# Attention of a gated transformer stack: two banks for side products with a fixed schedule, scaled q and k, division by tile, joint turns and projections

## The chip, the cores and the metric

The kernel runs on one core of a Trainium2 chip as one program. The metric is the device time in microseconds of that core. TensorE is PE in the profile (its weight loads PEld), VectorE is DVE, ScalarE is ACT, GpSimd is POOL and SyncE is SP.

## The reference

Sixteen sequences of 256 tokens, 256 wide, pass through eight stages on one resident x. Five of them hold attention, and they are what the change touches. Each normalises rows, projects to q, k and v for 16 heads, and projects the result back. In a0 (stage 0, context of 77 keys, additive mask), a1 (stage 1, causal self-attention over 256 keys with rotary q and k) and a4 (stage 4, 77 keys, scores clipped to 100 and masked) a head has 16 columns. In a2 (stage 2, 77 keys) and a6 (stage 6, 77 keys, one k and v shared by all heads) it has 64. The core of all of them, here the causal one:

```python
q = (x @ wq).reshape(B, S, HEADS, HEAD_DIM).transpose(0, 2, 1, 3)
scores = jnp.einsum("bhqd,bhkd->bhqk", q, k) * HEAD_DIM ** -0.5
attn = jax.nn.softmax(jnp.where(causal, -jnp.inf, scores), axis=-1)
out = jnp.einsum("bhqk,bhkd->bhqd", attn, v)
return out.transpose(0, 2, 1, 3).reshape(B, S, EMBED) @ wo
```

Between them lie two expert stages, a gated feed-forward and two linear stages, which stay as they are.

## The kernel before

Float32 matrices are split into a high and a low float16 part, and `three_products` (L408) makes each product of three float16 matmuls. `Attention` (L416) holds the plan of a stage and `attention` (L466) writes it out for each engine. A batch is one sequence: two query tiles of 128 rows. Its heads are cut into units, 8 a batch, or 12 in the causal stage: a unit is four blocks of scores in one PSUM bank (four heads, or two heads by two key tiles).

`over_steps` (L96) writes the same schedule for every engine: one step per unit, functions called in a fixed order in each step, work of the batches before and behind interleaved; the first two and last two batches are written out and the middle is a loop of two batches a turn. Engines run their streams in order and meet only in semaphores.

In step s TensorE does the scores of unit s+1 (banks 0 and 1), the float32 transposes of the probabilities of unit s-1 (banks 2 and 3, L699), a front job, the products with v of unit s-2 (banks 4 and 5), and an output job. ScalarE does the exponentials of unit s (L842), empties the front job, and takes the high float16 part of the transposed probabilities (`a_pT_hi`, L831). VectorE does the maxima of unit s+1 (L945), for the division of unit s-3 a reciprocal (L954) and a product (L972), between them the shift, which is the maximum times minus the scale (L962), then the low parts of the front job, and of the probabilities (`a_pT_lo`, L981).

The front jobs prepare the next batch: transposing the normalised x ("xT"; `a_xn`, L1018), projecting q, k and v, and in the narrow stages (16 columns a head) transposing stacks of float16 parts ("qT0", "qT1", "kT"; L791; emptied at L889 to L893 by ScalarE and at L1033 by VectorE). All of them use bank 6, one after the other: each waits on `f_free` until the one before is emptied. The output jobs use bank 7 and the semaphore `o_free`: for each query tile the transposes of the divided rows (`a_o`, L732) and then the projection and its addition to x or h (L1001, L1005, L1009). In a1 GpSimd turns q and k by the rotary tables (L613 to L625). During a0 and part of a2 GpSimd also splits expert weights (L331 to L334).

The plan of front jobs before, as (job, step):

```python
if self.dh == 16:
    self.fronts = [("xT", -8), ("q", -6.5), ("kv", -5), ("qT0", -4), ("qT1", -3), ("kT", -2)]
elif self.shared_kv:
    self.fronts = [("xT", -7), ("q0", -6), ("q1", -5), ("q2", -4), ("q3", -3), ("kv", -2)]
```

Of the kernel before, what the change touches and what calls it, by code (L numbers as in the profile page):

```python
# [415 lines left out]
class Attention:  # L416
# [6 lines left out]
    def __init__(self, tag, kind, weights, gate=None, shared_kv=False, add_mask=None, clip_mask=None,  # L423
# [4 lines left out]
        self.dh = 64 if kind == "cross64" else 16  # L428
# [3 lines left out]
        self.scale = self.dh ** -0.5 / (W_SCALE * W_SCALE)  # L432

        if self.causal:
            self.units = [(0, h, 4, [0]) for h in (0, 1, 8, 9)]
            self.units += [(1, h, 2, [0, 1]) for h in (0, 1, 4, 5, 8, 9, 12, 13)]
            self.fronts = [("xT", -12), ("q", -11), ("k", -10), ("v", -9),
                           ("qT0", -6), ("qT1", -5), ("kT0", -4), ("kT1", -3)]  # L440
        else:
            self.units = [(t, h, 4, [0]) for t in range(2) for h in (0, 1, 8, 9)]
            if self.dh == 16:
# [8 lines left out]
        self.q_and_k = len(self.fronts) - (2 if self.dh == 64 and not self.shared_kv else 0)  # L452
        self.nu = len(self.units)
        self.nf = len(self.fronts)

        self.o_chunks = HEADS * self.dh // P
        parts = max(1, self.o_chunks // 4)
        self.outs = []
        for t in range(2):
            last = max(i for i, u in enumerate(self.units) if u[0] == t)  # L460
            self.outs += [("turn", t, k, last + 4 + k) for k in range(parts)]
            self.outs += [("project", t, 0, last + 4 + parts)]
        self.no = len(self.outs)


def attention(nc, c, a, next_weights, experts=None):  # L466
# [7 lines left out]
    dh, kw, nu, nf, no, units = a.dh, a.kw, a.nu, a.nf, a.no, a.units  # L474
    nkt = a.key_tiles
    wide = a.kind == "cross64"
    v_heads = 1 if a.shared_kv else HEADS
    with ExitStack() as ctx:
# [8 lines left out]
        k_chunks = 1 if a.shared_kv else HEADS // 2  # L487
        qt = [[sb(f"qT_{p}{i}", [P, HEADS // 2, SEQ], F16) for p in q_parts] for i in range(2)]
# [65 lines left out]
        if a.causal:  # L554
            both = ["xT", "v"]
# [6 lines left out]
        def turned_w(m):  # L562

            return (m + 7) // 8 * 8
# [100 lines left out]
        def _(pe):  # L665
# [3 lines left out]
            def scores(b, s):  # L669
# [6 lines left out]
                if u == 0:  # L676
                    wait(pe, f_free, b.count(nf, a.q_and_k))
# [1819 lines left out]
```

## Time and profile before

| | us |
|---|---|
| median of 3 runs | 4363.4 |
| lowest and highest | 4359.96, 4381.35 |
| span of the profiled execution | 4380.5 |
| TensorE busy in it (76%) | 3323.1 |
| VectorE busy (64%) | 2813.7 |
| ScalarE busy (43%) | 1894.7 |
| GpSimd busy (26%) | 1143.1 |

The times of a view are counted from the first instruction of the span. The profiled execution is one of its own; its span lies 17 us over the median. A matmul's duration holds its pipeline's length, so matmuls behind each other overlap, and their cost is read from start to start. The granted clock is a share of 2.4 GHz; 0.5 is 1.2 GHz. An idle time stands in brackets behind a row, with what ended it.

### The profile page before, as it was taken

Reading aid. Unit: us, or ns where it says so; the run is one execution under the profiler, and the core shown is the slowest. Engines: PE = TensorE matmul, PEld = TensorE weight load, DVE = VectorE, ACT = ScalarE, POOL = GpSimd, SP = SyncE. Lnnn points to the kernel's source line nnn. Section 1 sums busy time; section 2 is a strip of 40 time slices with the busy share of each in tenths; the row PEclk is TensorE's granted clock in tenths of the full one; section 3 lists DMA queues with packets and bytes.
Section 4 is the critical chain, followed back from the end, with each engine's and each line's share of the span. In section 5 each row is a group of like instructions: output and inputs, shape, how many; then the busy total and the mean of one; then the engine's idle time right before and its main releaser. Section 6 shows DMA issues by size and latency. Waiting matters only on the chain. (4 is left out here: it accounts for less than half of the span.)

```text
span 4380.5 us, 98635 instructions
## 1 busy us (share of the span) xinstructions
PE 3323.1 (76%) x34694; PEld 2626.5 (60%) x34694; DVE 2813.7 (64%) x7732; ACT 1894.7 (43%) x5306; POOL 1143.1 (26%) x1081
## 2 busy tenths in 40 slices
PE   4999599999349999479999249994127459998994
PEld 3666366766228888467778126662026348887883
DVE  4777476666674555467666767886673367775556
ACT  2656376666213344145555026762002136664331
POOL 6880232221324444486000200003004250000000
PEclk8767698777569999799999557775559769999997
DMA  3440000000327777443000000002015510000001
GB/s 113 145 144 15 1 2 0 0 0 1 99 83 212 228 232 224 133 131 103 2 2 2 13 3 5 3 2 87 15 48 170 140 30 1 0 0 4 0 0 41
DMA packets 149198, 266.47 MB, mean 61 GB/s; under 512 B 14414, under 2 KB 98190, under 8 KB 148990
## 3 DMA queue, kind: packets, MB, share of 16 engines
q1 hardware_dynamic: 123246, 221.12, 15.6%
q0 software_dynamic: 25744, 42.45, 4.6%
q8 instruction: 145, 2.38, 0.2%
q14 instruction: 63, 0.52, 0.0%
HBM read 195.89 MB, written 67.63 MB: 60 GB/s over the span
## 5 line engine op out<-in xcount | busy, mean ns | idle before, releaser
L981 DVE TENSOR_TENSOR a_pT_lo<-bank,a_pT_hi 77x512 f16<-77x512 f32 (+1 forms) x704 | 479.3, 681 | 168.5 <-ACT a_pT_hi L831 165.9
L842 ACT ACTIVATE a_exp<-bank,a_shift 128x77 f32<-128x77 f32 (+1 forms) x2048 | 554.7, 357 | 43.7 <-DVE a_shift L962 41.6
L699 PE MATMUL bank<-ident,a_exp 128*77 128x128 f32 (+1 forms) x2816 | 534.8, 320 | 0.0
L831 ACT CAST a_pT_hi<-bank 77x512 f16<-77x512 f32 (+1 forms) x704 | 412.5, 586 | 77.8 <-PE bank L699 75.3
L699 PEld LDWEIGHTS bank<-ident,a_exp 128*77 128x77 f32 (+1 forms) x2816 | 356.6, 166 | 39.0 <-issue 4.0
L391 POOL TENSOR_TENSOR norm_tmp<-mean_var,consts 128x32 f32<-128x32 f32 x8 | 1.9, 235 | 1387.9 <-DVEq L370 1387.9
L411 PE MATMUL bank<-a_v_hi,a_pT_hi 77*128 77x17 f16 (+2 forms) x2816 | 312.9, 184 | 50.1 <-DVE a_pT_lo L981 45.4
L945 DVE TENSOR_REDUCE a_top<-bank 128x4 f32<-128x308 f32 (+2 forms) x576 | 310.4, 539 | 26.0 <-PE bank L689 12.9
L411 PEld LDWEIGHTS bank<-a_v_hi,a_pT_hi 77*128 77x128 f16 (+1 forms) x2816 | 255.2, 101 | 97.6 <-DVE a_pT_lo L981 78.5
L413 PE MATMUL bank<-a_v_hi,a_pT_lo 77*128 77x17 f16 (+2 forms) x2816 | 303.2, 181 | 0.0
L412 PE MATMUL bank<-a_v_lo,a_pT_hi 77*128 77x17 f16 (+2 forms) x2816 | 303.1, 181 | 0.0
L1621 ACT ACTIVATE m_silu<-bank 128x256 f32<-128x256 f32 x304 | 116.5, 383 | 387.2 <-PE bank L413 381.9
L1511 POOL DMA_INDIRECT m_rows_to_add_to<-m_y,m_to_rows x112 | 186.0, 1661 | 369.0 <-DMA m_rows_to_add_to<-m_y,m_to_rows 214.2
L1654 DVE SCALAR_TENSOR_TENSOR m_prod<-bank,m_silu 128x256 f32<-128x256 f32 x304 | 128.6, 423 | 224.8 <-ACT m_silu L1621 224.6
L412 PEld LDWEIGHTS bank<-a_v_lo,a_pT_hi 77*128 77x128 f16 (+1 forms) x2816 | 251.7, 101 | 12.8
L413 PEld LDWEIGHTS bank<-a_v_hi,a_pT_lo 77*128 77x128 f16 (+1 forms) x2816 | 244.1, 98 | 0.0
L687 PE MATMUL bank<-a_kT_stack,a_qT_stack 64*128 64x77 f16 (+1 forms) x1792 | 235.4, 231 | 8.9 <-ACT a_kT_stack L893 7.9
L766 PE MATMUL bank<-ident,a_xn 128*128 128x128 f32 x320 | 71.9, 367 | 187.8 <-DVE a_xn L1018 187.4
L411 PE MATMUL bank<-m_xT_hi,h_resident 128*128 128x256 f16 x736 | 206.6, 281 | 6.1 <-DMA h_resident<-l0e_split 3.5
L411 PE MATMUL bank<-weights,a_oT_hi 128*128 128x256 f16 x704 | 205.5, 292 | 6.3 <-DVE a_oT_lo L992 6.3
L413 PE MATMUL bank<-m_xT_hi,h_resident 128*128 128x256 f16 x736 | 206.7, 281 | 0.0
L412 PE MATMUL bank<-m_xT_lo,h_resident 128*128 128x256 f16 x736 | 206.5, 281 | 0.0
(424 smaller groups left out, 10710.7 us busy)
## 6 DMA issues: line engine op xcount, KB each, us to landing
h_resident<-l0e_split SPq DMA_DIRECT2D x20, 1536.0 KB, 6.9
weights<-l0e_split SPq DMA_DIRECT2D x20, 1536.0 KB, 6.5
w_stage<-in_w_l0e SPq DMA_DIRECT2D x72, 256.0 KB, 2.9
l0e_split<-expert_split SPq DMA_DIRECT2D x72, 256.0 KB, 2.5
h_resident<-l2e_split SPq DMA_DIRECT2D x16, 1024.0 KB, 5.6
h_resident<-l0e_split SPq DMA_DIRECT2D x20, 768.0 KB, 4.7
weights<-l0e_split SPq DMA_DIRECT2D x20, 768.0 KB, 4.7
w_stage<-in_w_l2e SPq DMA_DIRECT2D x48, 256.0 KB, 2.9
```

Source lines behind the costliest of these rows:

```text
L411: nc.tensor.matmul(out, ah, bh, start=first, stop=False)
L412: nc.tensor.matmul(out, ah, bl, start=False, stop=False)
L413: return nc.tensor.matmul(out, al, bh, start=False, stop=last)
L687: last = nc.tensor.matmul(out, qp[0], kp[0], start=True, stop=not diagonal)
L699: last = nc.tensor.transpose(c.bank[2 + u % 2][0:kw, blk * P:(blk + 1) * P], e[u % 2][:, blk * kw:(blk + 1) * kw], c.ident[:])
L831: nc.scalar.copy(pt[u % 2][0][0:kw, :], c.bank[2 + u % 2][0:kw, :]).then_inc(p_hi, 1)
L842: last = nc.scalar.activation(e[s % 2][:, i * w:(i + 1) * w], src[:, i * w:(i + 1) * w], ACT.Exp, bias=shift[:, s % 2, i:i + 1], scale=a.s ...
L945: nc.vector.tensor_reduce(top[:, u % 2, 0:nh], src, AX.X, ALU.max).then_inc(top_done, 1)
L981: nc.vector.tensor_tensor(pt[u % 2][1][0:kw, :], c.bank[2 + u % 2][0:kw, :], pt[u % 2][0][0:kw, :], ALU.subtract).then_inc(p_lo, 1)
L1511: nc.gpsimd.indirect_dma_start(out=r.total_rows, out_offset=bass.IndirectOffsetOnAxis(ap=to_rows[b.off % 2][:, t:t + 1], axis=0), in_=y[b. ...
L1621: nc.scalar.activation(silu[ring(b, s)][:], c.bank[ring(b, s)][:, 0:SEQ], ACT.Silu, scale=1.0 / W_SCALE).then_inc(silu_done, 1)
L1654: nc.vector.scalar_tensor_tensor(out=prod[ring(b, s)][:], in0=c.bank[ring(b, s)][:, SEQ:2 * SEQ], scalar=1.0 / W_SCALE, in1=silu[ring(b, s ...
```

## The change

- Side jobs. Front and output jobs become one list `jobs` of (job, bank, step), each with its own semaphores `full`, `hi` and `done`. Bank 6 is served between transposes and products with v, bank 7 behind these; ScalarE and VectorE empty bank 6 at the end of the same step, bank 7 in the next one. A job waits for the job before it in its bank (`before`) and for what it reads.
- Scale. ScalarE writes q times 2^-5 and k times the rest of the scale, so the scores need no factor; the maximum is written negated by the reduction and the shift operation is gone. VectorE's low parts take the factor in one operation.
- Division. In the narrow stages the products with v of all 16 heads of a tile lie in one bank (4 or 5), with one reciprocal and one product a tile. The wide stages divide by unit as before, both operations next to each other.
- Joint turns. In the narrow stages one job transposes both tiles' rows and one projects both. In the wide stages each tile still has two turns and one projection.
- Emptying of turned stacks. kT and kT0 go from ScalarE to VectorE, and VectorE copies them as float32 words; ScalarE writes two copies of q or k in one operation.

```diff
-                self.fronts = [("xT", -8), ("q", -6.5), ("kv", -5), ("qT0", -4), ("qT1", -3), ("kT", -2)]
+                self.jobs = [("xT", 6, -8), ("q", 6, -6), ("qT0", 6, -4), ("qT1", 6, -1),
+                             ("kv", 7, -7), ("kT", 7, -3), ("turn", 7, 11), ("proj", 7, 14)]
             elif self.shared_kv:
-                self.fronts = [("xT", -7), ("q0", -6), ("q1", -5), ("q2", -4), ("q3", -3), ("kv", -2)]
+                self.jobs = [("kv", 6, -6), ("q1", 6, -5), ("q2", 6, -2), ("turn00", 6, 5), ("turn01", 6, 7), ("turn10", 6, 9),
+                             ("xT", 7, -7), ("q0", 7, -6), ("q3", 7, -1), ("proj0", 7, 8), ("turn11", 7, 11), ("proj1", 7, 12)]
             else:
-                self.fronts = [("xT", -8), ("q0", -7), ("q1", -6), ("q2", -5), ("q3", -4), ("k0", -3),
-                               ("k1", -2.5), ("v0", -2), ("v1", -1)]
+                self.jobs = [("xT", 6, -8), ("q0", 6, -6), ("q1", 6, -5), ("q3", 6, -2), ("turn00", 6, 5), ("turn01", 6, 7),
+                             ("turn10", 6, 9), ("k0", 7, -6), ("q2", 7, -3), ("k1", 7, -2), ("v0", 7, -1), ("v1", 7, 1),
+                             ("proj0", 7, 8), ("turn11", 7, 11), ("proj1", 7, 12)]
...
-            self.fronts = [("xT", -12), ("q", -11), ("k", -10), ("v", -9),
-                           ("qT0", -6), ("qT1", -5), ("kT0", -4), ("kT1", -3)]
+            self.jobs = [("xT", 6, -14), ("q", 6, -12), ("k", 6, -11), ("qT0", 6, -6), ("qT1", 6, -4),
+                         ("v", 7, -11), ("kT0", 7, -4), ("kT1", 7, -3), ("turn", 7, 15), ("proj", 7, 17)]
...
+            def side_job(b, s, bank):
+                for what, of, at in a.jobs:
+                    if of != bank or at != s:
                         continue
-                    wait(pe, f_free, b.count(nf, n))
+                    ready = a.before(what, b)
+                    if ready is not None:
+                        wait(pe, done[ready[0]], b.count(1, ready[1] + 1))
...
-            over_steps(pe, nu, (scores, early_front, turn_probs, front, times_v, output))
+            over_steps(pe, nu, (scores, turn_probs, early, times_v, late))
...
-            over_steps(act, nu, (exps, early_front, front, probs_hi, output))
+            over_steps(act, nu, (exps, late, stacks, probs_hi, early) if a.causal else (exps, late, probs_hi, early))
...
+                wait(dve, exp_done, b.count(nu, u - 1))
...
-                nc.vector.tensor_reduce(top[:, u % 2, 0:nh], src, AX.X, ALU.max).then_inc(top_done, 1)
...
-                nc.vector.tensor_scalar(shift[:, u % 2, 0:nh], top[:, u % 2, 0:nh], -a.scale, None,
-                                        ALU.mult).then_inc(shift_done, 1)
+                nc.vector.tensor_reduce(shift[:, u % 2, 0:nh], src, AX.X, ALU.max, negate=True).then_inc(top_done, 1)
...
+                    t = a.last_unit.index(s - 3)
+                    nh, bank, part, n, heads = HEADS, c.bank[4 + t], t, t, slice(0, HEADS)
...
+                nc.vector.reciprocal(rden[:, part, 0:nh], sums[:, :, dh]).then_inc(rden_done, 1)
+                dve.wait_ge(rden_done, b.count(norms, n + 1))
...
+                    elif what == "kT":
+                        dve.wait_ge(full[what], b.count(1, 1))
+                        last = nc.vector.tensor_copy(flat(kt[par][0][:].bitcast(F32)), src[:, 0:8 * kc // 2])
...
-            over_steps(dve, nu, (maxima, reciprocals, shifts, normalise, early_front, front, probs_lo, output, clip_bounds))
+            over_steps(dve, nu, (maxima, late, normed_rows, divide, probs_lo, early, clip_bounds))
```

## Rows read from the trace of the kernel before

**Rows 1.** The page's part 2: granted TensorE clock in 40 slices of 109.5 us.

```profile
PEclk8767698777569999799999557775559769999997
```

**Rows 2.** Stretch, its us; busy PE, PEld, DVE, ACT, POOL; clock; DMA share, GB/s: five stages.

```profile
50.00:486.00 436.00, 376.16 (x3744) 271.40 (x3744) 314.38 (x896) 256.54 (x800) 246.67 (x238) 0.73 0.30 90
500.00:1112.00 612.00, 556.88 (x5760) 410.65 (x5760) 400.78 (x1168) 386.81 (x912) 165.18 (x177) 0.78 0.00 1
1868.00:2425.00 557.00, 506.33 (x6428) 413.64 (x6429) 369.70 (x911) 285.28 (x849) 154.06 (x146) 0.95 0.16 47
2580.00:2993.00 413.00, 368.14 (x3744) 266.80 (x3744) 319.02 (x979) 274.52 (x800) 0.23 (x2) 0.74 0.01 3
3540.00:3998.00 458.00, 424.78 (x5630) 365.65 (x5631) 347.03 (x895) 268.57 (x833) 45.89 (x48) 0.95 0.03 8
```

**Rows 3.** The same view: single batches, groups of four, and parts of one batch.

```profile
2770.90:2797.20 26.30, 24.51 (x236) 17.64 (x236) 19.71 (x61) 17.16 (x51) 0.00 (x0) 0.69 0.01 3
2797.20:2819.10 21.90, 19.92 (x234) 14.79 (x234) 19.76 (x61) 16.83 (x50) 0.00 (x0) 0.89 0.02 4
226.00:338.70 112.70, 101.56 (x932) 73.39 (x932) 83.52 (x210) 63.87 (x200) 99.37 (x94) 0.64 0.47 142
338.70:428.30 89.60, 84.49 (x937) 62.73 (x936) 63.56 (x208) 63.63 (x200) 0.00 (x0) 0.83 0.01 3
813.40:827.10 13.70, 13.70 (x87) 9.77 (x87) 7.82 (x23) 6.00 (x18) 3.89 (x4) 0.50 0.00 0
840.80:844.20 3.40, 3.40 (x34) 2.71 (x34) 2.59 (x9) 1.64 (x4) 0.00 (x0) 0.51 0.00 0
813.40:851.00 37.60, 35.41 (x362) 26.24 (x361) 25.18 (x75) 24.23 (x58) 10.11 (x10) 0.77 0.00 0
2152.80:2190.70 37.90, 33.91 (x404) 28.02 (x402) 22.13 (x58) 17.68 (x54) 0.00 (x0) 0.86 0.01 2
2190.70:2221.70 31.00, 30.23 (x404) 25.02 (x402) 21.83 (x58) 17.63 (x54) 0.00 (x0) 1.00 0.01 3
3831.20:3857.20 26.00, 25.48 (x357) 22.19 (x354) 20.52 (x57) 16.59 (x53) 0.00 (x0) 1.00 0.00 0
```

**Rows 4.** Timeline of TensorE in a6 (start us, us); group starts alone.

```profile
3812.65 0.21 PE L411 MATMUL bank<-a_kT_hi,a_qT_hi 64*128 64x77 f16 x1
...
3813.17 0.66 PE L699 MATMUL bank<-ident,a_exp 128*77 128x128 f32 x4
...
3813.67 0.27 PE L411 MATMUL bank<-a_xT_hi,weights 128*128 128x256 f16 x1
...
3814.98 0.20 PE L411 MATMUL bank<-a_v_hi,a_pT_hi 77*128 77x65 f16 x1
...
3815.44 0.21 PE L411 MATMUL bank<-a_kT_hi,a_qT_hi 64*128 64x77 f16 x1
```

**Rows 5.** Waits of TensorE in a2: us in total, times, longest.

```profile
PE bank L411 <- issue: 16.7, 5, 3.6
```

**Rows 6.** Timeline of TensorE in a4, the transposes of the k stack.

```profile
2742.87 0.45 PE L791 MATMUL bank<-ident_h,a_k_stack 77*128 77x77 f16 x8 [0.91 <-DVE a_qT_stack L1033]
```

**Rows 7.** Waits of TensorE in a1: us in total, times, longest.

```profile
PE bank L411 <- DVE a_pT_lo L981: 34.2, 50, 1.4
```

**Rows 8.** Timeline of VectorE in a4: start us, duration us.

```profile
2766.01 0.17 DVE L954 RECIPROCAL a_rden<-bank 128x4 f32<-128x4 f32 x1
2766.12 0.17 DVE L962 TENSOR_SCALAR a_shift<-a_top 128x4 f32<-128x4 f32 x1
2766.22 0.22 DVE L972 TENSOR_TENSOR a_o<-bank,a_rden 128x64 f32<-128x64 f32 x1
2766.36 0.68 DVE L1033 COPY a_qT_stack<-bank 128x1024 f16<-128x1024 f16 x1
2766.95 0.68 DVE L981 TENSOR_TENSOR a_pT_lo<-bank,a_pT_hi 77x512 f16<-77x512 f32 x1
```

**Rows 9.** Timeline of ScalarE in a1: the copy of kT0.

```profile
843.68 1.01 ACT L891 COPY a_kT_stack<-bank 128x1024 f16<-128x1024 f16 x1 [1.68 <-PE bank L791]
```

More of the change, by code:

```diff
@@ L453, in __init__ @@
         self.nu = len(self.units)
[L454 to L463, printed above, removed]
+        self.at = {name: at for name, _, at in self.jobs}
@@ new lines, in __init__, with before @@
+        self.bank_of = {name: bank for name, bank, _ in self.jobs}
+        for bank in (6, 7):
+            steps = [at % self.nu for _, k, at in self.jobs if k == bank]
+            assert len(set(steps)) == len(steps), (tag, bank, steps)
+        self.last_unit = [max(i for i, u in enumerate(self.units) if u[0] == t) for t in range(2)]
+        self.first_unit = [min(i for i, u in enumerate(self.units) if u[0] == t) for t in range(2)]
+    def before(self, name, b):
+        mine = self.at[name]
+        past = [(db * self.nu + at, other, db) for other, bank, at in self.jobs if bank == self.bank_of[name]
+                for db in range(-4, 5) if db * self.nu + at < mine]
+        for _, other, db in sorted(past, reverse=True):
+            if b.i is not None or 0 <= b.off + db < b.n:
+                return other, db
+        return None
@@ L708, in times_v @@
                 wait(pe, p_lo, b.count(nu, u + 1))
-                if u == 0:
-                    wait(pe, f_free, b.count(nf, nf))
-                wait(pe, norm_done, b.count(nu, u - 1))
+                if wide and not a.shared_kv:
+                    if u in (0, 2):
+                        pe.wait_ge(done[f"v{u // 2}"], b.count(1, 1))
+                elif u == 0:
+                    pe.wait_ge(done["v" if a.causal else "kv"], b.count(1, 1))
+                if wide:
+                    wait(pe, norm_done, b.count(nu, u - 1))
+                elif u == a.first_unit[t]:
+                    wait(pe, norm_done, b.count(2, t - 1))
@@ L854, in front, with heads_out @@
-            def front(b, s, half=0):
+            def heads_out(b, s, bank):
                 par = b.off % 2
-                for n, (what, at) in enumerate(a.fronts):
-                    if at != s - half or what in ("qT1", "kT1"):
+                for what, of, at in a.jobs:
+                    if of != bank or at != s or what in ("qT1", "kT", "kT0", "kT1", "proj", "proj0", "proj1"):
                         continue
-                    act.wait_ge(f_full, b.count(nf, n + 1))
+                    src = bank_of(what)
+                    act.wait_ge(full[what], b.count(1, 1))
@@ L906, in front @@
-                if a.causal and not half:
-                    for i, at in enumerate((-8, -6)):
-                        if at == s:
-                            act.wait_ge(rot_step, b.count(8, 4 * i + 4))
-                            st, blks = ((qs, (0, 2)), (ks, (0, 1)))[i]
-                            for blk in blks:
-                                last = nc.scalar.copy(st[:, :, :, blk, :], rot[i][:])
-                            last.then_inc(stack_hi, 1)
-            def early_front(b, s):
-                front(b, s, 0.5)
@@ new lines, in stacks @@
+            def stacks(b, s):
+                for i, at in enumerate((-8, -6)):
+                    if at == s:
+                        act.wait_ge(rot_step, b.count(8, 4 * i + 4))
+                        wait(act, full["qT1" if i == 0 else "kT1"], b.count(1, 0))
+                        st, blks = ((qs, (0, 2)), (ks, (0, 1)))[i]
+                        for blk in blks:
+                            last = nc.scalar.copy(st[:, :, :, blk, :], rot[i][:])
+                        last.then_inc(stack_hi, 1)
```

473 lines of the change are left out of this document (244 added, 229 removed).

## The prediction, made before the changed kernel was run

> **What bounds the kernel now.** I read the page's slices first: the granted TensorE clock swings between its two levels through the attention slices [rows 1]. Then I cut the trace into the five attention stages, which I call a0, a1, a2, a4 and a6 as the code does. They take 436, 612, 557, 413 and 458 us, 2476 of the 4380.5 us; the diff touches nothing else. Their mean clock is 0.73, 0.78, 0.95, 0.74 and 0.95 of full [rows 2]. Third came single batches, cut from one normalised input to the next [rows 3]; here the stages divide in two kinds.
>
> - The wide stages (64 columns a head, a2 and a6) run at 2.4 GHz with TensorE busy 30.2 of 31.0 and 25.5 of 26.0 us. Since a busy share of pipelined matmuls can flatter, I checked it with starts of groups [rows 4]: four score products 0.52 us, four float32 transposes 0.50, a q job of 12 products 1.31 (0.109 each), four products with v 0.46. A batch of a6 is 8 x (0.52 + 0.50 + 0.46) = 11.8, four q jobs 5.2, 48 projection products 5.2, five transposing jobs 2.5, short products 0.5: 25.2 to 25.5 against 26.0. The same sum for a2 (48 short k products 2.1, 24 products' worth of v 2.6, bias 0.4) is 29.8 against 31.0. So these are bound by TensorE's own work. Every second batch of a2 takes 37.9 instead of 31.0, at clock 0.86: TensorE stands 3.3 us on average (five times, 3.6 at most) at the loop's turn, put down to "issue" [rows 5], and runs at 1.2 GHz behind that.
> - The narrow stages (16 columns a head, a0, a1, a4) swing. In a4 a batch takes 21.9 us at mean clock 0.89 and 26.3 at 0.69; VectorE is busy 19.7 us in both. In the quick one VectorE is the bound, in the slow one TensorE at 1.2 GHz. What comes before a fall is seen in [rows 6]: TensorE stands 0.91 us until VectorE has copied qT1 out of bank 6, the only bank that the front jobs have. In a1 a batch is 37.6 us, 13.7 + 3.4 of them at 1.2 GHz with TensorE busy in all of the 13.7, VectorE 25.2 and ScalarE 24.2 [rows 3]; a wait for the low parts of the probabilities recurs every batch, 34.2 us in all [rows 7].
>
> **The change, part by part.**
>
> 1. Operations removed. The shift op goes (the maximum comes negated, q and k come scaled): start to start it holds VectorE 0.10 us [rows 8]. In the narrow stages reciprocal and division go from once a unit (0.11 + 0.14) to once a tile of 16 heads. Neither form exists before; per tile I take 0.12 for the reciprocal, 0.08 waiting for it with nothing between, and 0.35 for the 256 columns, between 0.14 for 64 and 0.59 for a 512-word copy; bounds 0.35 and 0.8. For a0 and a4: 8 x 0.35 - 2 x 0.55 = 1.7 us off VectorE a batch, less the kT copy that it takes from ScalarE (0.4), so 1.3. For a1 with 12 units: 4.0 - 1.1 - 0.6 (kT0) = 2.3. ScalarE loses kT there (kT0's copy is 1.01 us, [rows 9]) and one of two stack copies' fixed cost: 0.7 to 1.0 a batch. In a2 and a6 only the shift goes, 0.8 us of VectorE, which does not bound: nothing.
> 2. Copies as float32. The stacks' turned halves are copied as 512 words instead of 1024 halves. I cost this at zero: the old copy lasts 0.68 us for its 1024 elements (0.59 start to start), and so does the 512-column subtraction behind it [rows 8]; bounds 0 and -0.3 us a copy. The Trainium skill, "VectorE: DVE Perf Modes", section on the TRN2 errata, says that reinterpreting 16-bit data as wider words halves the time of a copy; by that two or three copies a batch would give 0.3 us each, some 35 us of VectorE in the narrow stages together. The row speaks against it: the old copy already moves two halves in the time of one word.
> 3. Two banks and a fixed schedule. The side jobs, before at consecutive steps in one bank, each waiting for the one before to be emptied, now alternate between banks 6 and 7, and the second bank's jobs are emptied one step later. In a0 and a4 each of the eight steps has exactly one job. The waits of [rows 6] go. Moved are also the output turn and projection, once a batch for both tiles in the narrow stages: the same products, two VectorE and ScalarE ops of half size become one. What is late next is VectorE. For a4: 19.7 - 1.3 = 18.4 us of VectorE, about 17 of TensorE at 2.4 GHz by the groups of [rows 4], 16.4 of ScalarE.
> 4. Added waits. TensorE waits for the named job before each consumer and each reuse of a bank; behind such a wait stand the products with v and the next scores, and for those VectorE and ScalarE. The jobs waited for lie two or more steps (over 4 us) back, except in-bank neighbours, where an emptying (about 1.5 us) fits beside the other three groups of the step (1.5 us). I take 0; bound +0.3 us a step in a2 and a6, whose banks are full at seven or eight of eight steps. VectorE's maximum now waits for the exponentials of two units back: cover is one whole step.
> 5. More semaphores to clear and longer warm-up (a1 starts 14 steps ahead): 0 to +5 us a stage; I take none.
>
> **The sum, stage by stage**, against the profiled 4380.5 us:
> - a4: the quick batch, 21.9, less 1.3 is 20.6. With a job in every step TensorE works some 17 of 20.6 us, evenly, so I let it keep 2.4 GHz. 16 x 20.6 + 20 for start and end = 350: -63 (-25 to -85).
> - a0: four batches behind the POOL work took 89.6 us, 22.4 each; four beside it 28.2, at clock 0.64 [rows 3]. After: 20.3, and 23.5 beside POOL (between 20.3 and 26.9): 12 x 23.5 + 4 x 20.3 + 8 = 371: -65 (-25 to -100).
> - a1: 17.1 us at half clock, TensorE busy, are 8.6 at full: 37.6 - 8.6 = 29.0, above the 23 of VectorE and ScalarE and about 26 of TensorE. 16 x 29 + 10 = 474: -138 (-60 to -175).
> - a2: 0.4 a batch and somewhat in the first ones, the loop's turn stays: -12 (+40 to -45). a6 the same: -12 (+40 to -35).
> Together -290: 4090 us. The median of the three runs is 17 us under the profiled one, so I forecast 4073 us.
>
> **Rivals.**
> - Only the removed operations count (0.14): the swing of the clock stays, because it follows how full TensorE is and not which bank it waits for. For: TensorE at full clock has slack in a4. Then 16 x (1.3 + 2.3 + 1.3) = 78 us: 4285.
> - The narrow stages reach their fullest engine (0.15): a0 and a4 at 19, a1 at 26.5, and the wide ones lose their last gaps: 290 + 16 x (1.6 + 2.5 + 1.6) + 40 = 420, so 3940. Against: no batch now runs within 2 us of its fullest engine in a narrow stage.
> - The loop's turn shows elsewhere (0.06): once a1 and a6 have nothing else to wait for, they stand as a2 does, 6.9 us at five turns each: +69, so 4142.
> - Slower (0.05): the evened jobs leave TensorE small gaps in every step and it never gets 2.4 GHz in the narrow stages. From 21.9 at 0.89 to 26.3 at 0.69, a batch of a4 and a0 would be 30.5 at 0.5: 16 x 30.5 = 488, +75 and +52; a1's other 20.5 us would stretch by up to 18: +290. That is some 4760. It decides where the narrow stages' mean clock falls under about 0.68; it is 0.73 to 0.78 now. The Trainium skill, "TensorE: Matmul & The Clock Gate", section "A second HAM failure mode: psum-queue depth-cycling", describes it: small idles between groups of matmuls make the clock swing although no single idle is long. The trace agrees in that 0.91 us stood before a fall.
>
> **How the numbers follow.** Main case 0.60 at 4073, own range 3980 to 4180. Leaving out the slower case and the outer part of "only the removed operations", the range is 3940 to 4240. This kernel's measurement tells about 0.5% (22 us) from no change. All cases but the last are faster by more; of 0.95 I move 0.03 for a loss in the wide stages that eats a small gain: faster 0.92, same 0.03, slower 0.05.
>
> **What would show it.** Mean clock over 0.9 in the narrow stages and no drop at the qT1 copy (step 3); shift gone, two divisions a batch (1); copies still 0.6 us (2); a2 and a6 within 3% (4). Wrong would be: the narrow stages' clock unchanged; TensorE waiting for side jobs in a2 or a6; a2's long batches vanishing.

## The result, and the profile after

The changed kernel takes 4232.4 us (median of four, 4218.9 to 4238.1) against 4372.4 for the kernel before on the same chip (four, 4360.0 to 4381.7): ratio 0.967, 95% interval 0.964 to 0.970. The forecast was 4073 us. The direction is right, but the gain is 140 us where the prediction added up 290. The profiled execution spans 4236.4 us.

A stage is measured from here on from its first normalised input to its last result, which is 4 to 16 us shorter than the stretches of the prediction. By the view of windows over these stretches the kernel before takes 420, 596, 549, 408 and 454 us in a0, a1, a2, a4 and a6, and the kernel after:

```profile
50.90:446.70 395.80, 352.74 (x3730) 263.11 (x3730) 251.71 (x495) 239.49 (x736) 246.47 (x236) 0.80 0.32 99
481.90:994.80 512.90, 467.46 (x5704) 358.71 (x5704) 358.13 (x634) 367.49 (x878) 161.60 (x160) 0.96 0.00 1
1763.50:2267.40 503.90, 479.99 (x6403) 403.19 (x6403) 353.84 (x781) 291.94 (x848) 153.46 (x144) 0.98 0.17 51
2431.00:2838.30 407.30, 365.71 (x3730) 270.59 (x3730) 297.39 (x639) 260.05 (x736) 0.00 (x0) 0.73 0.01 3
3391.20:3851.30 460.10, 425.27 (x5608) 363.61 (x5608) 330.44 (x767) 274.01 (x833) 46.54 (x48) 0.98 0.03 8
```

(Columns as in [rows 2]: stretch, its us, busy PE, PEld, DVE, ACT, POOL, clock, DMA share, GB/s.) So a0 gives 24 us, a1 83, a2 45, a4 1, and a6 costs 7: 146 in all. In a4 and a6 the steady batches, behind the first few, got longer (the last eight of a4 from a mean of 24.7 to 25.6 us, those of a6 from 26.0 to 27.7), and only shorter first batches hide that in the sums. The clock column says where the forecast fails: a1's rose from 0.79 to 0.96, a4's stayed (0.74, now 0.73). Single batches, in the same view, answer to [rows 3]: two neighbouring batches of a4, one of a1, one of a6, then a0 beside the POOL work and behind it, four batches each.

```profile
2661.90:2689.70 27.80, 25.86 (x237) 18.67 (x236) 18.49 (x42) 16.36 (x48) 0.00 (x0) 0.62 0.01 3
2689.70:2713.10 23.40, 21.34 (x237) 15.87 (x236) 18.67 (x42) 16.08 (x48) 0.00 (x0) 0.79 0.01 3
782.20:813.00 30.80, 28.61 (x360) 22.18 (x360) 22.56 (x42) 23.12 (x56) 10.11 (x10) 1.00 0.00 0
3602.70:3630.40 27.70, 26.25 (x352) 22.65 (x352) 20.15 (x50) 16.89 (x53) 0.00 (x0) 1.00 0.00 0
190.20:290.90 100.70, 91.21 (x939) 67.72 (x938) 64.13 (x126) 59.59 (x185) 89.39 (x85) 0.74 0.48 146
345.40:427.00 81.60, 73.12 (x939) 56.20 (x936) 58.70 (x125) 59.06 (x185) 0.00 (x0) 0.96 0.00 1
```

VectorE's busy time in a batch of a4 fell from 19.7 to 18.6 us, as costed, but the batches take 23.4 and 27.8 us where they took 21.9 and 26.3. a6's batch grew from 26.0 to 27.7 at full clock, so there it is not the clock. TensorE's busy time in it is 0.8 us longer, and its waits are 1.3 us where those of the kernel before are 0.45. The waits over four batches of a6 (us in total, times, longest):

```profile
PE bank L411 <- DVE a_xT_lo L1068: 2.1, 4, 0.6
PE bank L411 <- DVE a_oT_lo L1048: 2.1, 4, 0.5
PE bank L411 <- DVE a_qT_lo L1049: 0.9, 4, 0.2
```

These are jobs that need the result, or the bank, of the job one step before them: q0 behind the transposed input (both in bank 7, at steps -7 and -6), proj1 behind turn11 (bank 7, steps 11 and 12). In a4 the timeline of the quick batch, VectorE, ScalarE and TensorE together (start us, duration us), shows what precedes the fall of the clock:

```profile
2702.12 0.56 ACT L948 CAST a_oT_hi<-bank 128x512 f16<-128x512 f32 x1
2702.59 0.58 ACT L873 CAST a_pT_hi<-bank 77x512 f16<-77x512 f32 x1
2702.72 0.69 DVE L1048 TENSOR_TENSOR a_oT_lo<-bank,a_oT_hi 128x512 f16<-128x512 f32 x1 [0.16 <-ACT a_oT_hi L948]
2703.06 1.01 ACT L933 COPY a_qT_stack<-bank 128x1024 f16<-128x1024 f16 x1
2703.32 0.68 DVE L1025 TENSOR_TENSOR a_pT_lo<-bank,a_pT_hi 77x512 f16<-77x512 f32 x1
...
2704.06 0.18 PE L411 MATMUL bank<-a_v_hi,a_pT_hi 77*128 77x17 f16 x1 [1.04 <-DVE a_pT_lo L1025]
...
2707.61 0.39 PE L411 MATMUL bank<-weights,a_oT_hi 128*128 128x256 f16 x1 [0.80 <-DVE a_kT_stack L1063]
...
2711.04 0.44 PE L715 MATMUL bank<-a_kT_stack,a_qT_stack 64*128 64x77 f16 x4
```

The output turn of bank 7 (emptied one step late) and qT0 of bank 6 are emptied in the same step, so the probabilities' low parts come late and TensorE stands 1.04 us. Then the joint projection waits for kT of the step before (0.80) and runs from 2707.61 to the next scores at 2711.04, 3.4 us at half clock in which TensorE gives VectorE and ScalarE nothing new.

So my theory at this point: two banks help, but this schedule takes the gain back in a0, a4 and a6, by (a) jobs at neighbouring steps that depend on each other, (b) two emptyings in one step, (c) the joint projection. Rivals: only the removed operations count; or the narrow stages fall to half clock whatever the schedule.

### The profile page after: what moved, and what is told of

Its sections match the earlier page's. It is cut to its first block and busy times, and to the rows that moved or that the text cites. A ratio compares the mean times of both kernels' runs of the same rounds, so it can differ in the third digit from the quotient of the medians.

```text
span 4236.4 us, 96997 instructions
## 1 busy us (share of the span) xinstructions
PE 3203.3 (76%) x34694; PEld 2570.1 (61%) x34694; DVE 2676.6 (63%) x6276; ACT 1858.1 (44%) x5146; POOL 1145.1 (27%) x1081
## 5 line engine op out<-in xcount | busy, mean ns | idle before, releaser
L995 DVE TENSOR_REDUCE a_shift<-bank 128x4 f32<-128x308 f32 (+2 forms) x576 | 313.6, 544 | 368.7 <-PE bank L413 200.4
L727 PE MATMUL bank<-ident,a_exp 128*77 128x128 f32 (+1 forms) x2816 | 506.0, 307 | 1.1 <-ACT a_exp L884 0.5
L727 PEld LDWEIGHTS bank<-ident,a_exp 128*77 128x77 f32 (+1 forms) x2816 | 336.5, 159 | 38.0 <-ACT a_exp L884 2.6
L411 PE MATMUL bank<-weights,a_oT_hi 128*128 128x256 f16 x704 | 208.4, 296 | 41.9 <-DVE a_oT_lo L1048 22.7
L715 PE MATMUL bank<-a_kT_stack,a_qT_stack 64*128 64x77 f16 (+1 forms) x1792 | 222.7, 223 | 6.0 <-ACT a_exp L884 3.2
L411 PE MATMUL bank<-m_xT_hi,h_resident 128*128 128x256 f16 x736 | 207.7, 282 | 6.5 <-DMA h_resident<-l0e_split 3.6
L782 PE MATMUL bank<-ident,a_xn 128*128 128x128 f32 x320 | 61.7, 325 | 196.3 <-DVE a_xn L1034 173.9
L413 PE MATMUL bank<-weights,a_oT_lo 128*128 128x256 f16 x704 | 209.6, 298 | 0.0
L412 PE MATMUL bank<-weights,a_oT_hi 128*128 128x256 f16 x704 | 209.4, 298 | 0.0
```

The costliest lines, as they stand in the source:

```text
L411: nc.tensor.matmul(out, ah, bh, start=first, stop=False)
L412: nc.tensor.matmul(out, ah, bl, start=False, stop=False)
L413: return nc.tensor.matmul(out, al, bh, start=False, stop=last)
L715: last = nc.tensor.matmul(out, qp[0], kp[0], start=True, stop=not diagonal)
L727: last = nc.tensor.transpose(c.bank[2 + u % 2][0:kw, blk * P:(blk + 1) * P], e[u % 2][:, blk * kw:(blk + 1) * kw], c.ident[:])
L995: nc.vector.tensor_reduce(shift[:, u % 2, 0:nh], src, AX.X, ALU.max, negate=True).then_inc(top_done, 1)
```

## The experiments

In the list of jobs a number such as 6,-5 is the bank and the step; a batch has eight steps in a0 and a4, so step 11 falls together with step 3 of the batch behind it. "Filler" are products whose result nobody reads. All stages of all kernels, in us, from one profiled execution each; ratios are to the kernel before on the same chip (medians 4358 to 4378). The expectations of the first runs count a stage to its last instruction of any engine, 4 to 17 us longer. a2's time differs between 488 and 510 among kernels whose a2 is the same as after's; the spread kernel was profiled twice (327 and 333 in a0, 349 and 342 in a4).

| kernel | a0 | a1 | a2 | a4 | a6 | median | ratio |
|---|---|---|---|---|---|---|---|
| before | 420 | 596 | 549 | 408 | 454 | 4372 | 1 |
| after | 396 | 513 | 504 | 407 | 460 | 4232 | 0.967 |
| before, both removals | 371 | 544 | 522 | 402 | 443 | 4226 | 0.968 |
| before, shift removed | 403 | 595 | 551 | 394 | 443 | 4358 | 0.998 |
| after, division once a unit | 403 | 514 | 510 | 404 | 455 | 4249 | 0.972 |
| after, 16-bit copies | 393 | 514 | 496 | 407 | 461 | 4228 | 0.968 |
| after, jobs moved | 367 | 514 | 503 | 391 | 445 | 4177 | 0.956 |
| after, turn and projection by tile | 370 | 510 | 507 | 390 | 457 | 4189 | 0.959 |
| after, filler products | 352 | 514 | 488 | 389 | 460 | 4164 | 0.953 |
| after, jobs spread | 327 | 511 | 501 | 349 | 441 | 4079 | 0.934 |
| after, second spread | 344 | 514 | 491 | 378 | 441 | 4117 | 0.942 |
| spread, kT1 moved | 333 | 557 | 504 | 339 | 442 | 4136 | 0.944 |
| the same with filler | 337 | 562 | 489 | 341 | 441 | 4124 | 0.942 |
| after, jobs spread, again | 333 | 510 | 502 | 342 | 445 | 4080 | 0.933 |

### The removed operations alone

```diff
-  tensor_reduce(top, src, max); tensor_scalar(shift, top, -a.scale)
+  tensor_reduce(shift, src, max, negate=True)
-  reciprocal, product with it: every unit
+  narrow stages: units of a tile gather in bank 4 + t; both once a tile
```

> The kernel before with the removed operations alone: no shift operation (the maximum comes negated), in the narrow stages reciprocal and division once a tile of 16 heads; one bank for the side jobs, their order and the copies as before. Left out: the scale of the scores, which the kernel after puts into q and k; the exponential is taken at scale 1. Rival 'only the removed operations count' of the forecast: 16 x (1.3 + 2.3 + 1.3) = 78 us less, total 4285-4310, a1 606 to about 570, a0 and a4 by 20 each. My theory now, with two banks' gain shown in a1 and none in a4: a4 gains 5 to 25 us, since VectorE bounds its quick batches; a1 gains 10 to 40; a0 5 to 20; a2 and a6 within 5 us; total 4290-4350. If a4 falls well under the 413 of the kernel after, the two banks' schedule costs a4 what the removed operations gave it.

This kernel and the next leave out the scale of the scores. Measured: ratio 0.968 (0.958 to 0.977), as much as the whole change. The 78 us of the rival were half of it. My price was too low in a0 (49 us for 21), a1 (52 for 37), a2 (26 for nothing) and a6 (10 for nothing, all in its first batches), and too high in a4 (6 for 21). Two windows of a1 in this kernel, a whole batch and the part of it at half clock, and TensorE's waits in two batches:

```profile
709.57:742.10 32.53, 30.18 (x364) 23.00 (x360) 21.73 (x42) 24.06 (x58) 10.11 (x10) 0.95 0.00 0
732.10:735.50 3.40, 3.40 (x33) 2.51 (x32) 2.21 (x5) 1.29 (x4) 0.00 (x0) 0.51 0.00 0
```

```profile
PE bank L411 <- DVE a_pT_lo L987: 3.7, 5, 1.4
```

The stretch of 3.4 us at half clock is still there and the wait of 1.4 us before it too; the other one, 13.7 us [rows 3], is gone.

### The shift alone

The first of the two edits above.

> The kernel before with the shift operation alone removed (the maximum comes negated; left out: the scale of the scores, exponential at scale 1); reciprocal and division stay once a unit. The run with both removals took a0 from 420 to 371 us from first normalised input to last result, a1 from 596 to 544, a2 from 549 to 522, a4 from 409 to 402, a6 from 454 to 443. If the gain comes from the step's chain (maximum, shift, exponential, which ends every step's wait): most of it stays here, a1 at 545-565, a0 at 370-395, a2 522 and a6 443, total within 30 us of 4226. If it comes from VectorE's busy time in the narrow stages (0.8 us a batch for the shift against 1.7 for the divisions): a third stays, a1 575-590, a0 400-410, total 4290-4320.

Measured: 0.998 (0.994 to 1.001), no change that can be told; a1 keeps its batch of 37.6 us with both half-clock stretches. The profiled execution (4337.5) lay 20 us below this kernel's median, so whether its shorter a0, a4 and a6 (by 17, 14 and 10 us) owe anything to the shift is open. By the difference of the two kernels the division by tile is worth 51 us in a1 and 32 in a0, the shift nothing in a1. By the windows over a1 the shift took 14 us off VectorE's work and nothing off the stage, the divisions 28 us and 51: busy time is not what decides. In a batch of the kernel before, TensorE stands for the low parts of the probabilities three times, 0.25, 1.42 and 0.48 us, and the 13.7 us at half clock begin 2.6 us behind the last. The last, in the kernel before, without the shift, and with both removals (timeline of TensorE):

```profile
885.95 0.18 PE L411 MATMUL bank<-a_v_hi,a_pT_hi 128*128 128x17 f16 x1 [0.48 <-DVE a_pT_lo L981]
```

```profile
868.35 0.18 PE L411 MATMUL bank<-a_v_hi,a_pT_hi 128*128 128x17 f16 x1 [0.46 <-DVE a_pT_lo L971]
```

```profile
739.73 0.18 PE L411 MATMUL bank<-a_v_hi,a_pT_hi 128*128 128x17 f16 x1 [0.33 <-DVE a_pT_lo L987]
```

In most batches of the last kernel it is under a quarter of a microsecond. In the steady batches of these three kernels the long stretch goes with that wait. But its length does not decide alone: one of the first batches of the kernel before has 0.65 us at that place, with no fall behind it, and the kernel of the next experiment has 0.48 us in every steady batch without such a stretch. What sets it off stays open; shown is that either half of the change removes it.

### The division put back in the kernel after

```diff
-  narrow: s - 3 in a.last_unit, bank 4 + t, HEADS sums
+  every unit, bank 4 + u % 2, its own heads
```

> The changed kernel with one part undone: in the narrow stages reciprocal and division are done once a unit again (8 or 12 times a batch in place of 2), in banks 4 and 5 by turns; all else as after. In the kernel before, taking the same divisions away was worth 51 us of a1, 32 of a0 and nothing of a4 (two runs, with and without). If the division is worth its VectorE time wherever it stands: a1 and a0 slower by 30 us or more each, total 4290-4330. If it was worth so much in a1 for one reason, that its second stall (0.48 us) went and with it 13.7 us at half clock: here, with a1 at full clock and TensorE's own work setting the batch, most of it is hidden: a1 from 513 to 515-545, a0 +5 to +30, a4 0 to +15, total 4240-4290. a2 and a6 within 4 us except for the loop's turn.

Measured: 0.972 (0.968 to 0.975), against 0.967 for the change: the intervals overlap, and the medians are 17 us apart, less than the 30 us or more in a1 and in a0 of the first case; a0 has 8 us more, a4 4 less. a1 stays at 514 although VectorE is 31 us busier in it than in the kernel after (the same view of windows, a1 and one batch of it, and TensorE's waits in two batches):

```profile
489.13:1003.38 514.25, 478.03 (x5742) 359.05 (x5743) 388.75 (x956) 367.60 (x879) 161.70 (x160) 0.96 0.00 1
728.60:759.00 30.40, 28.92 (x360) 22.00 (x360) 24.27 (x62) 22.96 (x56) 10.10 (x10) 1.00 0.00 0
```

```profile
PE bank L411 <- DVE a_pT_lo L1014: 1.7, 4, 0.5
```

So each half of the change is worth about 130 us by itself (4358 less 4227 for the removed operations; 4378 less 4249 for the schedule, with the shift still gone), and the two together 140: in a1 both take away the same thing, the long stretch at half clock. The second case of the expectation holds, to 1 us in a1 and 4 in a4, and the forecast's rival that only the removed operations count does not.

### The copies as 16-bit elements again

```diff
-  tensor_copy(dst.bitcast(F32)[..], src)
+  tensor_copy(dst[..], src.bitcast(F16))
```

> The changed kernel with the copies of the stacks' turned halves (qT1, kT, kT0, kT1) as 1024 16-bit elements again in place of 512 words. By step 2 of the prediction (the old copy already moves two halves in the time of one word, 0.68 us both) no stage changes by more than 3 us and the total stays within 0.5% of 4232. By the rule that a reinterpretation as words halves such a copy, each would last about 1.3 us here against 0.68, two or three a batch: a0, a1 and a4 would each be 10 to 30 us longer, 4260-4310 in all.

Measured: 4228 us, no stage but a2 (one stand at the loop's turn instead of two) moves by more than 3 us. The copies of qT1 in the kernel after, and then in this one (ns, shortest, median, longest):

```profile
L1059 DVE COPY a_qT_stack<-bank x32: 674/680/693, 502.8 to 2816.2; 128x512 f32<-128x512 f32 x32
```

```profile
L1059 DVE COPY a_qT_stack<-bank x32: 673/680/692, 500.1 to 2804.1; 128x1024 f16<-128x1024 f16 x32
```

512 words and 1024 halves out of a bank take the same 0.68 us. The rule that the prediction set against the row (the Trainium skill, "VectorE: DVE Perf Modes", section on the TRN2 errata: bf16 data reinterpreted as 32-bit words is copied in half the time) does not show for these copies of float16 parts out of a bank.

### Jobs moved

```diff
 a0, a4
-  q 6,-6   qT1 6,-1   turn 7,11
+  q 6,-5   qT1 6,1    turn 7,12
 a6
-  xT 7,-7  q1 6,-5  turn11 7,11
+  xT 6,-8  q1 7,-5  turn11 6,11
```

> The changed kernel with its side jobs placed otherwise in the narrow stages a0 and a4 and in the wide a6; nothing else. In a0 and a4 the q job, the qT1 job and the output turn move by one or two steps (q at -5, qT1 at +1, turn at 12), so that each of the eight steps has exactly one side job to empty; in the kernel after, two fall into each of three steps and none into three others. In a6, q0 follows k and v instead of the transposed input in the neighbouring step, and the last output turn goes to bank 6, where the projection behind it need not wait for an emptying of the same bank. a1 and a2 stay, as controls. My theory (after's a4 stands behind double emptyings, 1.04 us before the product with v behind the qT0 copy, and the clock falls from there; a6 stands 0.59 and 0.52 us a batch for jobs of the step before): a4 from 413 to 350-385 us, its batches from a mean of 25.6 to 22-24; a0 from 413 to 380-405; a6 from 465 to 445-455, batch 26.6-26.9; total 4130-4190. Rival one (the lump of the joint projection, 3.5 us at half clock, is what stalls VectorE and ScalarE, wherever the jobs are emptied): a4 stays within 10 us of 413. Rival two (a narrow stage falls to half clock whatever the schedule, for it has too little for TensorE): a4's mean clock stays 0.70-0.75 and its time within 10 us. a1 522 and a2 513 within 3 us in every case.

Measured: 4177 us, a6 -15, a0 -29, a4 -17. a6's batch is 26.7 us, and over four batches the waits for the transposed input and half of those for the turned output are gone:

```profile
PE bank L411 <- DVE a_oT_lo L1048: 1.1, 4, 0.3
PE bank L411 <- DVE a_qT_lo L1049: 0.8, 4, 0.2
```

That settles (a) for a6: it is 1.0 of the 1.7 us, and the batch stays 0.7 us longer than before. a4 gained, but less than expected (391 for 350 to 385), for the move made two new neighbours. Two batches of a4:

```profile
PE bank L806 <- DVE a_oT_lo L1048: 2.8, 2, 1.4
PE bank L806 <- DVE a_q_stack L1049: 1.4, 2, 0.7
PE bank L411 <- DVE a_kT_stack L1063: 1.2, 2, 0.6
```

kT (step 5 of bank 7) now follows the turn (step 4), 1.4 us a batch; qT0 follows q, 0.7 us. The projection's wait for kT, 0.6, was 0.8 before the move.

### Turn and projection by tile

```diff
-  turn 7,11   proj 7,14
+  turn_0 7,7   proj_0 7,10   turn_1 7,12   proj_1 7,14
```

> The changed kernel with the output turn and the output projection of the narrow stages a0 and a4 done once for each of the two tiles again, as before the change (turns at steps 7 and 12, projections at 10 and 14, all in bank 7), the two banks and all else as after. That gives eight jobs in bank 7 and 6 taken together over ten places, two operations of half size in VectorE and ScalarE in place of one. If the 3.5 us lump of the joint projection is what costs a4 its gain: a4 from 413 to 370-395, a0 by 5 to 15 less. By my theory (double emptyings in one step, and the clock's fall behind them) the split helps little, since kv+q, turn+qT0 and proj+qT1 become kv+q and others of the same kind: a4 400-420, total 4215-4250. If the fixed cost of the added small operations rules (4 added, 0.1 to 0.2 us each, a batch): a4 +5 to +12. a1, a2, a6 within 3 us.

Measured: 4189 us, a4 390 and a0 370. This is what I expected if the lump (c) counts, and not by my theory, which gave it 0 to 13 us in a4. The clock stays at 0.74 to 0.77, so half-sized lumps may cost less even at the lower clock. But the edit is not clean, for it spread the emptyings too: no turn falls together with qT0 any more, the wait of 1.04 us is gone, and kT now stands behind the second turn (two batches of a4):

```profile
PE bank L807 <- DVE a_oT_lo L1064: 2.6, 2, 1.3
PE bank L411 <- DVE a_kT_stack L1079: 0.6, 1, 0.6
```

### Filler products

```diff
+  two matmuls 128x240 a step, result unread, before the wait for a_pT_lo
```

> The changed kernel with work added: in the narrow stages a0 and a4, TensorE does two more products of 240 columns (half precision, result never read, in the free end of banks 4 and 5) in every step, ahead of its wait for the probabilities' low parts. They cost 0.2 us a step at full clock by the size of the score products, 1.6 us a batch. If the clock is the mechanism (TensorE has some 17 us of work in a batch that VectorE bounds at 19 to 20, and falls to 1.2 GHz behind an idle stretch): mean clock of a4 from 0.72 to over 0.9 and a4 from 413 to 340-375 us, although work is added; a0 from 413 to 370-400; total 4130-4190. If the lumps and the emptyings bound the batch by themselves, whatever the clock: a4 within 10 us of 413 with a clock over 0.9, or slower. If the clock follows something that added columns do not touch: clock within 0.05 of 0.72 and a4 +5 to +25. a1, a2, a6 within 3 us.

Measured: 4164 us although work was added. a0's clock rises from 0.80 to 0.96 and it gives 44 us; a4's from 0.73 to 0.86, and it gives 18, less than the 38 that I wanted at least. So the clock is a mechanism, not merely a sign, and it is not a4's only one. (16 us of the total is a2, which this edit does not touch.) A mean of 23.8 to 23.9 us a steady batch in a4 came out of four different kernels by now (the removed operations alone, jobs moved, split, filler), which looked like a bound of its own.

### Jobs spread

```diff
 a0, a4
-  bank 6: xT -8, q -6, qT0 -4, qT1 -1
-  bank 7: kv -7, kT -3, turn 11, proj 14
+  bank 6: xT -8, q -5, qT0 -3, qT1 1, proj_1 15
+  bank 7: kv -7, kT -3, turn 11, proj_0 14
```

and a6 as moved above; one turn for both tiles, one projection a tile.

> The changed kernel with both repairs: a6 placed as in the first run of this study (445 us); in a0 and a4 the jobs are spread so that a job never needs the one of the step before in its own bank, and the projection is done once a tile, in two steps (bank 6: transposed input -8, qT1 1, q -5, qT0 -3, second projection 15; bank 7: k and v -7, turn 11, kT -3, first projection 14). Placement alone gave a4 390.6, the split alone 389.8, filler products 389.3. If the two costs are separate (waits of 1.54 and 0.87 us for the emptied bank, and the 3.4 us lump at half clock), their gains add: a4 365-378, batch 22.0-22.8, a0 340-355. If each only uncovers the other, or 23.9 us a batch is a bound of its own (it is the mean in four different kernels now): a4 385-393. Total 4110-4150 in the first case, 4160-4180 in the second.

And for a second series of it:

> The spread kernel again, the quickest so far (4079 us, two executions), with more rounds, for its ratio and to see how much a stage differs from one execution to the next: a4 was 349 us in it and 339 in a kernel with the same a4. 4070-4095 us, ratio 0.931 to 0.938; a1 511-514, a6 441, a0 327-335, a4 339-350, a2 490-504.

Measured: 4079 us, and 4080 (ratio 0.933, 0.930 to 0.936) in the second series. The stages a4 and a0, two batches of a4, and four of a0 beside the POOL work:

```profile
2352.93:2702.08 349.15, 309.83 (x3730) 241.04 (x3730) 297.25 (x654) 258.42 (x736) 0.00 (x0) 0.88 0.02 4
50.15:377.49 327.34, 291.62 (x3730) 227.72 (x3730) 258.12 (x510) 237.64 (x736) 246.99 (x236) 0.95 0.39 119
...
2533.40:2553.40 20.00, 17.61 (x231) 13.89 (x231) 18.50 (x43) 15.73 (x46) 0.00 (x0) 0.97 0.02 4
2553.40:2575.40 22.00, 20.54 (x236) 15.97 (x234) 18.73 (x43) 16.05 (x47) 0.00 (x0) 0.81 0.01 4
...
256.90:334.10 77.20, 70.39 (x939) 55.18 (x937) 65.25 (x130) 59.22 (x185) 68.40 (x65) 1.00 0.47 146
```

a4 gains 58 us where placement and split gained 17 and 18. The supposed bound of 23.9 was none. That the two repairs had hidden each other is not shown, for this placement is another than the moved one: it lacks the two neighbours that the move made, 1.4 and 0.7 us a batch or some 34 us a stage (an estimate from the rows shown there), and 17, 18 and 34 are already more than 58.

Nor does the list do all that the expectation says. TensorE's waits over six batches of a4:

```profile
PE bank L411 <- DVE a_kT_stack L1068: 5.0, 6, 0.8
PE bank L411 <- DVE a_pT_lo L1030: 3.8, 6, 0.6
PE bank L806 <- DVE a_xT_lo L1053: 1.4, 3, 0.6
```

The projection still stands behind kT in bank 7, as in the kernel after, and qT1 now behind the transposed input in bank 6. TensorE has no side job in two of the eight steps and two in three others. What this kernel has even are the emptyings, one in each step but for the two half projections, and no wait in these rows is over 0.8 us. a0's four batches beside the POOL work take 19.3 us each at full clock, less than the 20.4 of the kernel after behind that work.

### A second spread

```diff
+  bank 6: xT -8, q -6, kT -4, qT0 -3, proj_1 15
+  bank 7: kv -8, turn 11, proj_0 13, qT1 -1
```

> As the kernel before it in this list, with another spread in a0 and a4 (bank 6: transposed input -8, q -6, kT -4, qT0 -3, second projection 15; bank 7: k and v -8, turn 11, first projection 13, qT1 -1): TensorE has no side job in two of the eight steps and two in two others, VectorE and ScalarE have at most one large emptying in each. If what matters is that the emptyings are spread, it is as quick as the other spread, a4 within 8 us of it. If what matters is that TensorE has a job in every step (clock), it is slower than the other by 10 to 30 us in a4, with a lower clock.

Measured: 4117 us, a4 29 us longer than the first spread, clock 0.81 against 0.88. That is what the second case expected, but the run cannot tell the two cases apart: both spreads leave TensorE without a side job in two steps and give it two in three. They differ in the emptyings, of which this one has two in two of the steps (the transposed input with qT1, kT with the turn), and in qT0, which sits behind kT in the same bank. Two batches of a4:

```profile
PE bank L806 <- DVE a_kT_stack L1068: 2.4, 2, 1.4
PE bank L411 <- DVE a_pT_lo L1030: 1.3, 2, 0.6
```

How much is the emptyings and how much that wait stays open.

### kT1 moved in a1, and filler on top

```diff
 a1
-  qT0 6,-6   qT1 6,-4   kT1 7,-3
+  qT0 6,-7   qT1 6,-5   kT1 6,-3
```

> The spread kernel that ran at 4079 us, and in a1 the second half of the keys' turn goes from bank 7, behind the first half's job of the step before, to bank 6 in the same step, with the two q turns one step earlier, so that it waits for nobody. In the kernel after, TensorE stands 0.65 us a batch of a1 for that emptying. If that wait lies on a1's path: a1's batch from 30.7 to 30.0-30.2, a1 511 to 500-504, total 4065-4075. If the two waits for the probabilities' low parts behind it (0.68 and 0.56 us) take it up: batch 30.5-30.8, no change. a0 327, a4 349, a6 441 and a2 490-501 within 4 us either way.

> The same with two products of 240 columns (never read) in every step of a0 and a4, as in the run with filler. There the clock of a4 rose from 0.726 to 0.855 and a4 lost 18 us; with the jobs spread the clock is 0.881 and TensorE's own waits are 4.7 us of a 21.2 us batch. If a clock under 1.0 still costs a4 time: clock over 0.95, a4 from 349 to 335-345, a0 327 to 320-330. If VectorE and ScalarE (20.6 and 20.1 us busy for two batches' 43.3, so some ten a batch each by the counted work, and their chain) set the batch now and the clock falls into slack: a4 349 to 362, for the filler's 1.6 us of work a batch stands on the path. Total 4050-4065 in the first case, 4070-4090 in the second.

Measured: 4136 us: a1 is 46 us slower, and the mistake is mine and of kind (a). The step of kT1 in bank 6 is the one before the transposed input of a batch to come. Two batches of a1 (waits of TensorE), and one (windows):

```profile
PE bank L782 <- DVE a_kT_stack L1064: 3.1, 2, 1.6
PE bank L411 <- DVE a_pT_lo L1030: 1.8, 4, 0.7
PE bank L806 <- POOL a_q_stack L642: 1.2, 2, 0.6
```

```profile
711.10:745.20 34.10, 31.03 (x362) 23.51 (x360) 22.50 (x41) 23.27 (x56) 10.11 (x10) 0.90 0.00 0
```

A wait of 0.65 us was traded for one of 1.6, and the clock of the batch fell from 1.00 to 0.90; together the batch is 3.4 us longer. With filler in a0 and a4 (4124 us) a4's clock is 0.96 for 0.93, and the stage takes 341 for 339: so a higher clock gave nothing more there. (The expectation names busy times that I had added up wrongly. By the windows VectorE is busy 18.5 us in the quick batch of 20.0 in a4 of the spread kernel, so it is nearest to being the bound, as its second case has it.)

## Why the prediction was wrong, point by point

- **The bound before.** Right for a1, and the runs say more: both stretches at half clock come behind a wait for the low parts of the probabilities, and either the division by tile or the schedule is enough to take the long one away.
- **Step 1, operations.** VectorE's times were right in size (in a4, 19.7 less 1.3 against 18.5 to 18.7 measured). From start to start the reciprocal with its wait holds VectorE 0.29 us and the division 0.34, in place of 0.20 and 0.35. But I priced the removed operations as busy time, 78 us. Alone they gave 144 by the stages, and the division on top of the schedule 17 (the shift was not put back). A cost in busy time was the wrong measure in a stage whose clock hangs on a wait.
- **Step 2, copies.** Right: nothing.
- **Step 3 is the one that failed**: "In a0 and a4 each of the eight steps has exactly one job", from which evenness and full clock were to follow. True of issuing alone. Bank 7 is emptied one step later, so VectorE and ScalarE have two emptyings in three steps (2, 4 and 7) and none in three (1, 3 and 5); kT and the projection are neighbours in one bank; and the projection is 3.4 us in one piece. TensorE stands 1.04 us behind such a pair of emptyings, and a4's clock stayed at 0.73. The size hangs on this step: a4 gained 1 us for 63, a0 24 for 65. With the emptyings spread and the projection in two, a4's forecast of 350 us (by the longer stretch of the prediction) is met to a few us, 342 and 349, and a0's 371 is beaten, 327 and 333. The neighbours kT and projection stayed in that kernel, so they are not what held these gains back; how they are shared between the emptyings and the lump is not shown. The emptyings could have been read from the list of jobs before any run.
- **a1**, 83 us for 138. 27 of the missing 55 are the batch, 30.7 for 29.0: three waits for the low parts remain in it, up to 0.7 us, and kT1's, all of them at clock 1.00 (waits over the stage a1 of the kernel after):

```profile
PE bank L411 <- DVE a_pT_lo L1025: 21.9, 44, 0.7
PE bank L806 <- DVE a_kT_stack L1059: 10.5, 16, 0.8
```

  The other 28 were never there: I took 37.6 us for all sixteen batches, but the first six of the kernel before take 28.7, 35.7, 35.1, 32.4, 33.4 and 32.7 (normalised input to normalised input).
- **a0 beside POOL**: 25.2 us a batch for 23.5. I had let these batches keep 3.2 us more than the others, without saying what the POOL work costs them. In the spread kernel the batches beside it take 19.3 us at clock 1.00, so what was lost there was lost by the schedule and the clock.
- **Step 4, waits at nothing.** In a6 the batch is 1.7 us longer, within the bound of 2.4 and not the 0 that I took; 1.0 of it are the in-bank neighbours. That an emptying fits beside the other three groups of the step fails in bank 7, whose emptying starts a step late.
- **a2**, 45 for 12. The waits for the low parts of k, 11.9 us before, are 1.0, and the stands at the loop's turn (five, 16.7 us, before [rows 5]) are now two, with two batches over 36 us in place of four:

```profile
PE bank L411 <- issue: 7.8, 2, 3.9
```

  I had named the vanishing of the long batches as what would show me wrong, and had forecast that the stand stays. The two banks are not what removes it: the kernel before with both removals has one bank and none of these stands, and its a2 takes 522 us. What decides whether TensorE stands there is open: the same a2 took 488 to 510 us in different kernels.
- **The rivals.** Only the removed operations: its sum (4285) was off by its price, and what it says of the swing is contradicted by the moved kernel, where the order of the jobs alone raised the clock from 0.80 to 0.88 in a0 and from 0.73 to 0.78 in a4, and by the spread one. The slower case has its mechanism in a0 and a4, where waits of about 1 us go with a low clock, but not its price, for a1 gained. The fullest engine is reached in no narrow stage of the kernel after. The loop's turn does not stand elsewhere: no wait put down to "issue" in a0, a1, a4 or a6 is over 1.5 us in any kernel.
- **The spread kernel and the forecast.** That its 4079 us come within 6 us of the 4073 is luck in part: it gained 93, 84, 48, 59 and 13 us in the five stages, where the prediction had 65, 138, 12, 63 and 12.

## What to carry to other kernels

When side work goes through several accumulation banks, write out three lists against the step: what TensorE issues, what is emptied (and by whom), and what each job needs from the one before it in its bank; a job in every step says nothing by itself: the kernel after has it, and the quickest kernel here has not. Price a removed operation by the wait that it shortens and by what the clock does behind that wait. Test two repairs of one stage together before calling the remainder a bound, and before calling them additive or not see which waits each of them brought in. Where a stage warms up over several batches, add up its batches and do not multiply the steady one.

## What the runs showed of the hardware

- TensorE's clock falls behind waits well under 2 us: 1.42 us in a1 of the kernel before, 1.04 us in a4 of the kernel after. The Trainium skill, "TensorE: Matmul & The Clock Gate", section "A second HAM failure mode: psum-queue depth-cycling", tells of such swings behind small idles, and these rows agree. The length of a single wait does not tell whether it falls: 0.46 to 0.48 us late in a1's batch was followed by 13.7 us at 1.2 GHz in the kernel before and without the shift, while with the division put back 0.48 us, and in the kernel after 0.68 us, had full clock behind them in the steady batches.
- Work whose result nobody reads, 256 products more in a0, took 44 us off the stage with the clock at 0.96 for 0.80.
- Near full clock more filler gave nothing: from 0.93 to 0.96 in a4 the stage took 341 us for 339.
- A copy out of a bank takes VectorE 0.68 us for 1024 halves as for 512 words.
- POOL's splitting of the experts' weights, 247 us of work and 137 GB/s of transfers beside a0, costs the attention steps nothing visible once the jobs are spread: 19.3 us a batch beside it, with POOL busy 68.4 of 77.2 us, and 20.0 to 22.0 us a batch in a4 with POOL idle. (The 137 GB/s are the mean of a0 from 60 to 340 us in the spread kernel; in the stretch shown above it is 146.)
